# A two-layer graph network on one core: the one-hot of the edge types made on ScalarE in two activations

### What is the reference?

```python
x_ = h[src]; y_ = h[dst]
c = w_comp[etype]                                # 16 coefficients of the edge type
xb = jnp.einsum('ei,bio->ebo', x_, weight)       # 16 bases
msg = jnp.einsum('eb,ebo->eo', c, xb)
x_hat = x_ @ A1_w.T + A1_b
y_hat = y_ @ A2_w.T + A2_b + rel_emb[etype]
a = jnp.tanh(relu(jnp.sum(x_hat * y_hat, -1) / scale))
nei = segment_sum(a[:, None] * msg, dst)
curr = h[src[last_e]] @ self_loop_weight         # last_e: each node's last edge
h_new = relu(where(in_deg > 0, nei + curr, 0))
```

### What was edited?

The one-hot moves from VectorE's program to ScalarE's. For a type t and a partition p, VectorE wrote `t == p`. ScalarE writes the square of `p - t`, and then, in place, `max(1 - square, 0)`. It is called between `src_copy` of the next step and `finish` of the step before, and for the first two steps ahead of the loop. A new semaphore orders the two activations, and ScalarE waits for both readers of the buffer, `relate` and `compose`, of two steps back.

```diff
+        one = sb("one", [P, 1])
+        apart = sem("apart")
@@ ScalarE
+            def one_hot(s):
+                both = onehot[:, s.slot(2), :, :]
+                wait_in(act, s, types_in)
+                wait_step(act, s, rel_done, lag=2)
+                wait_step(act, s, comp_done, lag=2)
+                act.activation(both, types[:, s.slot(2), :, :], ACT.Square, bias=row_id[:, 0:1],
+                               scale=-1.0).then_inc(apart, 1)
+                wait_step(act, s, apart)
+                act.activation(both, both, ACT.Relu, bias=one[:, 0:1], scale=-1.0).then_inc(onehot_ready, 1)
...
                     src_copy(ahead)
+                if s.plus(2).exists():
+                    one_hot(s.plus(2))
                 if behind.exists():
                     finish(behind)
...
+            one_hot(Step(4, 0, 0))
+            one_hot(Step(4, 0, 1))
             comp_copies(Step(4, 0, 0))
@@ VectorE
+            link(dve.memset(one[:, :], 1.0))
...
-            def one_hot(s):
-                wait_in(dve, s, types_in)
-                wait_step(dve, s, rel_done, lag=2)
-                dve.tensor_scalar(onehot[:, s.slot(2), :, :], types[:, s.slot(2), :, :], row_id[:, 0:1], None,
-                                  ALU.is_equal).then_inc(onehot_ready, 1)
...
                 products(s, 11, 14)
-                if later.exists():
-                    one_hot(later)
                 if hot(later):
                     find_lane(later)
                 products(s, 14, 16)
...
-            one_hot(first_step)
-            one_hot(first_step.plus(1))
```

### What does the profiler show before the change?

How to read it: one execution, slowest core, us unless ns; L and a number is a source line. 1 busy time by engine, 2 the same in 40 slices (tenths; PEclk the granted TensorE clock), 3 DMA queues, 4 the chain that set the end, 5 groups by cost and what they waited for, 6 DMA issues and landing times.

```text
span 6715.7 us, 74361 instructions
## 1 busy us (share of the span) xinstructions
PE 4283.1 (64%) x22577; PEld 1859.9 (28%) x22577; DVE 3050.0 (45%) x4804; ACT 908.4 (14%) x1615; POOL 3242.6 (48%) x3358
## 2 busy tenths in 40 slices
PE   1546776776767676683047767776767766677671
PEld 0223333333333333232012322222222222222221
DVE  1443433433333343343335555555555555555563
ACT  0320000000000000011011111111111111111111
POOL 7354444445444444524755445454444454445435
PEclk6768888888888888886568888888878888878885
DMA  5012222222222222222223333333333333333321
GB/s 220 7 37 62 62 61 55 63 58 58 58 56 63 56 61 56 61 64 50 47 76 94 85 91 90 86 91 83 89 86 88 86 93 82 89 86 92 82 65 36
DMA packets 409728, 491.07 MB, mean 73 GB/s; under 512 B 165539, under 2 KB 313376, under 8 KB 407456
## 3 DMA queue, kind: packets, MB, share of 16 engines
q1 hardware_dynamic: 270048, 247.20, 15.0%
q0 software_dynamic: 107328, 133.71, 8.9%
q10 hardware_dynamic: 32256, 109.07, 4.1%
HBM read 344.25 MB, written 145.38 MB: 73 GB/s over the span
## 4 chain that ended last, share of the span: by engine, by line
PE 41%; another core or an unknown queue 32%; issue 18%; DVE 4%; ACT 2%; DMA 1%; ACTq 1%; DVEq 0%; POOL 0%; SPq 0%; POOLq 0%
PE psum L1240 9%; PE psum L1324 7%; PE psum L1333 4%; PE psum L1398 4%; PE psum L1380 3%; PE psum L1277 3%; PE psum L1287 2%; DVE late L1083 1%; PE psum L1203 1%; PE psum L1350 1%; PE psum L1407 1%; PE psum L1362 1%; PE psum L1226 1%; PE psum L1216 1%
## 5 line engine op out<-in xcount | busy, mean ns | idle before, releaser
L609 POOL DMA_INDIRECT xg<-h_dram,src_idx x1566 | 1529.6, 977 | 1615.4 <-ACT early L768 1139.0
L609 POOL DMA_INDIRECT xg<-in_x_dram,src_idx x1394 | 1325.6, 951 | 1353.0 <-DMA src_idx<-in_src_t 943.3
L1083 DVE TENSOR_TENSOR late<-late,psum 128x512 f32<-128x512 f32 x1664 | 1092.8, 682 | 1345.3 <-remote 789.7
L1240 PE MATMUL psum<-late 128*128 128x448 bf16 x5670 | 1222.2, 370 | 126.5 <-issue 126.2
L1324 PE MATMUL psum<-comp,sel 128*128 128x512 bf16 x1664 | 684.8, 438 | 585.5 <-issue 337.4
L1240 PEld LDWEIGHTS psum<-late 128*128 128x128 bf16 x5670 | 559.0, 101 | 841.7 <-issue 402.6
L977 DVE TENSOR_TENSOR late<-psum,lane_hot 128x448 f32<-128x448 f32 x270 | 168.5, 624 | 700.5 <-remote 381.0
L1324 PEld LDWEIGHTS psum<-comp,sel 128*128 128x128 bf16 x1664 | 164.1, 102 | 1151.2 <-issue 575.2
L1333 PE MATMUL psum<-late,basis 128*32 128x512 f32 x3328 | 460.1, 626 | 0.0
L1287 PE MATMUL psum<-hid,w 128*64 128x512 f32 x416 | 164.4, 731 | 437.6 <-ACT hid L711 422.3
L940 DVE TENSOR_TENSOR_SCAN dt_<-keep,dt_,psum 128x512 f32<-128x512 bf16 x206 | 262.5, 1274 | 328.6 <-remote 288.4
(11 more groups left out here) (151 smaller groups left out, 4098.7 us busy)
## 6 DMA issues: line engine op xcount, KB each, us to landing
sp_in<-spread SPq DMA_DIRECT2D x208, 256.0 KB
late<-type_dram SPq DMA_DIRECT2D x104, 512.0 KB
sum_rows<-early ACTq DMA_DIRECT2D x104, 512.0 KB
spread<-late ACTq DMA_DIRECT2D x16, 1664.0 KB
ea<-in_edge_t SPq DMA_DIRECT2D x104, 256.0 KB
keep<-keep_dram SPq DMA_DIRECT2D x832, 32.0 KB
max_rows<-out ACTq DMA_DIRECT2D x104, 256.0 KB
xg<-h_dram,src_idx POOLq DMA_INDIRECT x1566
```

The lines of the kernel that those rows point to most:

```text
L609: pool.indirect_dma_start(out=out, out_offset=None, in_=table, in_offset=bass.IndirectOffsetOnAxis(ap=index, axis=0), engine_sem=pool_issu ...
L1083: dve.tensor_tensor(prod[:, n % G_BUFS, :], x4[:, s.slot(2), g, :], bank[C_BANK[n]][:, :], ALU.mult).then_inc(prod_ready, 1)
L1240: last_ = pe.matmul(hot_bank[tile_slot(s, t)], class_hot[:, s.slot(2), HOT - hot_tiles(s) + t, c, :], x_parts[:, c, q, :], start=c == 0 an ...
```

### How long did it take before?

| what | value |
|---|---|
| median of three runs | 6712.64 us |
| the profiled execution's own time | 6717.84 us |
| its span in the profile | 6715.7 us |
| busy: PE, DVE, ACT, POOL | 4283.1 (64%), 3050.0 (45%), 908.4 (14%), 3242.6 (48%) |
| busy from 3300 to 6500 us (layer 1): PE, DVE, ACT, POOL | 2175.66, 1690.29, 520.22, 1561.57 of 3200 us |
| granted clock of TensorE in that stretch | 0.81 |
| ScalarE's table loads in the whole run | 4 (one at L693, two at L725, one at L759), 1283 ns each |

### What happened to the run time?

Run time went up by 3.8%.

The changed kernel took 6962.77 us, the median of nine runs (6932.85 to 6980.41), against 6708.57 us for the kernel before: 3.8% slower, ratio 1.0381, 95% interval 1.0358 to 1.0404. That is 254 us, and outside the range of the prediction.

What follows compares the result with a forecast made beforehand. It took layer 1's step as bound by a chain between TensorE, VectorE and ScalarE; 0 from ScalarE, 0 to 20 us less from VectorE, against some overhead of four added waits per step, gave 6710 us, range 6635 to 6790.

Steps and rivals of the forecast that it cites:

- The step is bound by a chain with pauses that no local wait explains: Layer 1: no engine fills the step of about 31 us; a chain passes between TensorE, VectorE and ScalarE.
- The 4.9 us between the end of the transposes and the copy of their results: Result copy on ScalarE: began at 4594.31, 4.9 us after its transposes ended, already late for a reason not shown.
- Taking 0.75 us from VectorE gives back 0 to 20 us: VectorE in layer 1: removal gives at most 78 us; freed time becomes a longer wait, so 10 to 20 us expected.
- ScalarE's pair takes 4.0 us, finds room for it and adds nothing: ScalarE between source copy and result copy: about 4.0 us per step, 415 us in all, fits in 8.1 us of room.
- No table loads are added: ScalarE's activations: only the square root brought table loads in the node stage, its square none, so none added.
- The strongest way to the other side: Result copy on ScalarE: a longer instruction stream makes it 0.6 us later in each of 104 steps, about 6775 us.

### Why was the prediction wrong?

The main cause of the 254 us: VectorE's comparison, 0.75 us in each step, also slowed GpSimd's gather of source rows beside it, from 0.94 to 1.24 us in the mean, and so held the later gathers of the step by 0.3 us (0.44 us together with a first gather that was longer too). With the comparison gone they follow each other without that hold, and the results of TensorE that come late while gathers are in flight are late by more: at the end of a step they were there 12.5 us after the end of their record and not 4.5 us (means of steps 12 to 95). Three runs show that the hold is what counts. With a comparison on constant data put back on VectorE the changed kernel took 6727.76 us (before: 6696.6 us on that chip). With a reduction of 0.91 us in its place, beside which a gather takes 0.95 us as it does alone, it took 6983.18 us. And a wait on GpSimd that holds the third gather by 0.74 us, with no instruction added on VectorE, brought the changed kernel from 6997.79 to 6731.84 us on one chip, where the kernel before took 6714.4 us. A hold of just 0.3 us on GpSimd was not tried.

Point by point:

- *The step is bound by a chain with pauses that no local wait explains.* Right, but the prediction left it there. Those pauses come with the gathers: with 14 of 15 gathers left out in each step the kernel before fell from about 6700 to 5589.57 us, its step from 30.4 to 18.7 us, and TensorE was busy for 1498 us out of 1500, at a granted clock of 1.00. The 4.9 us between the end of the transposes and the copy of their results were the sign to ask what runs in that time; the one engine busy all through it was GpSimd, with its gathers.
- *Taking 0.75 us from VectorE gives back 0 to 20 us, since VectorE then only waits longer.* This is the step that failed. The instruction was priced by VectorE's own time alone, and what it did to GpSimd beside it was put at nothing, without a reason. VectorE did wait longer, but by far more than it was spared: 0.6 us of work less in a step and 3.3 us of idle time more. The removal made the kernel slower: with the comparison gone and ScalarE's pair cut to 4 elements the kernel took 6935.99 us, 3.6% more than before. It was not VectorE's time either, as the runs with the reduction and with the comparison on constant data show. The Trainium skill, "Advanced Engine Details and Errata", section "VectorE Performance Modes", has it that VectorE's two-port modes and GpSimd's instructions block each other, as both use the second port to SBUF; it lists these modes for tensor_scalar, which the comparison is, and not for tensor_reduce. By that rule the gather beside the comparison can be longer and the one beside the reduction not, and the trace agrees: the gathers' mean is 977 ns with the comparison and 948 ns with the reduction, as with neither (947 ns).
- *ScalarE's pair takes 4.0 us, finds room for it and adds nothing.* Right to within 0.7%: 2.002 us each, and with VectorE's one-hot kept and the pair added on constant data the kernel took 6718.39 us against 6699.38 us, ratio 1.0035 (1.0003 to 1.0067).
- *No table loads are added.* Right: there are four in the whole run, as before.
- *The strongest way to the other side: the copy of the results later by 0.6 us in each step, by ScalarE's longer program, about 6775 us.* The place was right, and the reason and the size were not. The copy comes about 7 us later after the source copy (15.2 us of waiting and 4.0 us of the pair, against 12.1 us of waiting), for want of TensorE's results and not for ScalarE's instructions. VectorE's wait ahead of the next step's first product grew from 4.5 to 10.2 us, part of which returned in shorter waits ahead of the third and fourth product; 2.8 us a step remain, over the 92 steps of the loop about 256 us.

What stays open: why TensorE's results come late beside the gathers, whether it works later or only reports later, and why so small a hold decides how late. The traces say where the late stretch falls: in most steps of the kernel before, the changed one and the one with the gathers held, the last of the late results comes within 3 us of the end of the last gather. In the changed kernel it holds back the result copy and the next step's first product, while in the kernel with the gathers held the result copy starts 0.4 us after the end of the transposes' record and the fourth product waits for 7.8 us. The load of the types, 512 KB per step, is issued in the same microseconds, 6.5 us after the start of the source copy in the changed kernel and 5.5 us in the one with the gathers held; but in the kernel before it was 6.4 us, so its moment does not tell the fast kernels from the slow one. That the order of the transfers counts was not tried.

### What carries over to other kernels?

Price an instruction that is to be moved by what it does to its neighbours too: look in the timeline at the instructions of other engines beside it, and compare their length with that of their like. Where the profile shows waits that end on "remote" with the producer long done, find what is in flight through them before judging anything else: here the gathers shifted by less than half a us, and the kernel took 3.8% longer. And where the gathers' timing turns out to decide, a plain wait on GpSimd sets it without leaning on a side effect.

### What was not expected of the hardware?

- A comparison of VectorE over 2048 bf16 elements in SBUF lengthened the gather on GpSimd beside it from 0.94 to 1.24 us (mean of 84); beside a reduction of fp32 a gather took 0.95 us. VectorE's scan seems to do it as well: a first gather that began less than 0.9 us after the scan ended 0.75 us after the scan's end, and took up to 1.68 us. No run set the scan apart.
- The results of the transposes reached their waiter 12.5 us after the end of their record in the changed kernel (mean of steps 12 to 95, from the semaphore's rises), 4.5 us in the kernel before, and within 0.05 us with 14 of 15 gathers left out.
- With those gathers out the clock granted to TensorE was 1.00 from 3800 to 5300 us, where it was 0.83 before and 0.81 after the change. In the kernels with all gathers it fell from 1.0 to 0.5 (2.4 to 1.2 GHz) about once a step (87 times in steps 12 to 95 before the change), after TensorE had stood idle: at 4596.5 us, for one, where its last matmul had ended at 4591.9. The lower clock followed the waits.
- One chip ran the kernel before at 6873 us and the held kernel at 6764 us, where another showed 6714 and 6732 us. The changed kernel was not run on the first, so what the hold is worth there is not known.
